# Attention and experts on one core: pairs of probability tiles added on VectorE before the row sums, and the normalisation cut in two

## The chip, the cores and the metric

One Trainium2 chip; the program runs on 1 of its cores. The metric is the device time of one execution in microseconds (us); lower is better. Times "before" are three runs of the kernel before.

## What is computed

The reference, cut to what matters here. B = 8 batches of 512 tokens, 512 channels, 16 heads of 32 columns, a context of 384 channels, 8 experts.

```python
# attention block
q = (layernorm(x) @ Wq + bq); k = ctx @ Wk + bk; v = ctx @ Wv + bv      # 16 heads of 32
attn = softmax(clip(q @ k.T * 32 ** -0.5, -1e4, 1e4))                   # [8, 16, 512, 512]
x = x + tanh(g_xattn) * ((attn @ v) @ Wo + bo)
# expert block: top-1 of 8 experts, capacity 768
x = x + tanh(g_ffn) * moe(layernorm(x), router_w, w1, b1, w2, b2)
```

## The kernel before

The kernel has two parts after one another: `attention` (up to about 1,050 us of the profiled execution) and `experts`. The change is in `attention` alone.

Heads are taken in groups of four: 4 groups in a batch, 32 in all. `q` and `k` of a group are stored as two float32r parts each, and stacked so that one matmul over 96 rows gives a score tile. The work goes in **steps** `s`, 512 of them (16 in a group: 4 heads by 4 tiles of 128 queries; 64 in a batch), and every engine has its own loop over `s`; they meet at semaphores. In step `s`

- TensorE computes score tile `s` (`score`, L554), in one of two banks. It waits until the row maximum of tile `s - 2` has been taken. Then it computes the transposed score tile of step `s - TURN` = `s - 22` (`turned_score`, L565), in one of two other banks; four such tiles (one for each head) make a key tile `n`.
- VectorE takes the row maximum of score tile `s` (`row_max`, L780). The maxima of a group are transposed, widened and written through DRAM into an extra row of the stacked `q`, so that the transposed scores come out with the maximum subtracted (fill "m", L754 to L759).
- ScalarE takes the exponential of the transposed tile, into `prob` (L682), a ring of `QUADS` = 3 key tiles of 128 x 4 x 512.
- GpSimd clips a whole key tile in place once its four exponentials are there (`clip`, L424).
- In every fourth step TensorE weighs key tile `n` (`weigh`, in step 4n + 30): four matmuls of `v` against the four heads' probabilities into the four 32-row strips of `att_bank` (L579), and four of a strip of ones against the same probabilities into `sum_bank` (L582). The latter give the row sums. Both accumulate over the four key tiles of a group. Each is in float32 and stands as two records in the profile.

```python
            def weigh(n):
                pe.wait_ge(clipped, n + 1)
...
                for j in range(HG):
                    last = pe.matmul(sum_bank[j * D:(j + 1) * D, :], ones[:, 0:D], prob[n % QUADS][:, j, :],
                                     start=(k == 0), stop=(k == T - 1))
                last.then_inc(weighed, 1)
```

After the fourth key tile of a group VectorE normalises (`normalise`, L784 to L792): transpose of `sum_bank`, reciprocal, transpose back, product with `att_bank` into `att`, which SyncE stores. All four instructions stand in one step, after that step's `row_max`.

Between these stand the **fills**: the projections `q`, `k`, `v` of coming groups and the transposes of the next batch's `x` and context `c`, in one of two banks `proj_bank`. The table `PLAN` says in which steps of a batch (0 to 63) TensorE computes the parts of a fill. In the step of its last part ScalarE reads the bank (the high part, L650), and VectorE, one step later, the low part (`low`, L763 to L768). The next batch's layer norm is on VectorE too: `layernorm_stats` in steps 9 to 12 of a batch (L702), `layernorm_sums` in 14, the deviation on GpSimd in 16 (`pool_rsqrt`) and on VectorE in 28 (L72 to L78), and the scaling of `xn` in 29 to 32 (L716).

Of the kernel before, what the change touches and what calls it, by code (L numbers as in the profile page):

```python
# [80 lines left out]
def attention(nc, keep, early, Wo, x, ctx_in, Wq, bq, Wk, bk, Wv, attn_dram, rows_dram):  # L81
# [27 lines left out]
    EXP_FLOOR = math.exp(-64.0)  # L109
    HALVES = ((0, 0), (0, 2), (1, 0), (1, 2))  # L110
# [5 lines left out]
    PLAN += [((s,), "x", c, 1) for c, s in enumerate((37, 39, 40, 41))] + [((s,), "c", c, 1) for c, s in enumerate((43, 44, 45))]  # L116
    PLAN += [((47, 48, 49), "q", 0, 1), ((51, 52, 53), "k", 0, 1), ((60, 61), "v", 0, 1)]
# [35 lines left out]
    def lows(i):  # L153
        return sum(1 for f in FILLS[:i + 1] if f[1] in BY_DVE + BY_BOTH)

# [9 lines left out]
    with ExitStack() as ctx:  # L165
# [99 lines left out]
        weighed = sem("weighed")  # L265
        norm = sem("norm")
# [53 lines left out]
        def _(sp):  # L320
# [63 lines left out]
            for s in range(-1, LAST):  # L384
                for i in at_step.get(s, []):
                    _, kind, n, b = FILLS[i]
                    if kind == "x" and n == CT - 1 and b + 1 < B:
                        sp.wait_ge(fill_full, i + 1)
                        sp.dma_start(xn[:], xr[b + 1]).then_inc(x_in, 16)
                    if kind == "c" and n == CKT - 1 and b + 1 < B:  # L390
                        sp.wait_ge(fill_full, i + 1)
                        sp.dma_start(cx[:], cr[b + 1]).then_inc(ctx_in_s, 16)
                    if kind == "m":
                        lay_shift(n)
                for i in write_at.get(s, []):
                    write_parts(i)
                for i in read_at.get(s, []):
                    stack(i)
                u = s - TURN - WEIGH - NORM - 1
                if 0 <= u < TILES and u % GT == GT - 1:  # L400
                    g = u // GT
                    sp.wait_ge(att_done, g + 1)
                    sp.dma_start(attn_dram[g], att[g % 2][:]).then_inc(att_out[g % 2], 16)
                for u in range(B):
                    if s == BASE + 16 * u + 32:
                        load_att(u)
                    if s == BASE + ((33, 52, 72)[u] if u < 3 else 16 * u + 39):
                        load_residual(u)
                    if s == BASE + 16 * u + 64:
                        store_x1(u)  # L410
# [6 lines left out]
        def _(pool):  # L417
# [24 lines left out]
            for s in range(LAST):  # L442
                if s % BT == 16 and s // BT + 1 < B:
                    deviation(s // BT + 1)
# [9 lines left out]
        def _(pe):  # L454
# [113 lines left out]
            def weigh(n):  # L568
# [8 lines left out]
                for j in range(HG):  # L577
                    h = g % CT * HG + j
                    pe.matmul(att_bank[j * D:(j + 1) * D, :], v[:, k, h * D:(h + 1) * D], prob[n % QUADS][:, j, :],  # L579
                              start=(k == 0), stop=(k == T - 1))  # L580
                for j in range(HG):
                    last = pe.matmul(sum_bank[j * D:(j + 1) * D, :], ones[:, 0:D], prob[n % QUADS][:, j, :],  # L582
                                     start=(k == 0), stop=(k == T - 1))
                last.then_inc(weighed, 1)

# [13 lines left out]
        def _(act):  # L599
# [73 lines left out]
            for s in range(-1, LAST):  # L673
                u = s - TURN
                if 0 <= u < TILES:
# [3 lines left out]
                    if j == 0 and n >= QUADS:  # L679
                        act.wait_ge(weighed, n - QUADS + 1)  # L680
# [17 lines left out]
        def _(dve):  # L698
# [83 lines left out]
            def normalise(g):  # L782
                dve.wait_ge(weighed, (g + 1) * T)
                dve.transpose(sumT[:], sum_bank[:]).then_inc(norm, 1)  # L784
                dve.wait_ge(norm, 3 * g + 1)
                dve.reciprocal(rinv[:], sumT[:].rearrange("p (q d) -> p q d", d=D)[:, :, 0]).then_inc(norm, 1)
                dve.wait_ge(norm, 3 * g + 2)
# [67 lines left out]
            for s in range(-1, LAST):  # L855
# [3 lines left out]
                if 0 <= u < TILES and u % GT == GT - 1:  # L859
                    normalise(u // GT)  # L860
# [14 lines left out]
                if 0 <= s and b < B:  # L875
                    if q in range(9, 9 + T):
                        layernorm_stats(b, q - 9)
                    if q == 14:
# [686 lines left out]
```

## Time and profile before

| | before |
|---|---|
| median of 3 runs | 1936.61 us (1935.03 to 1937.86) |
| the profiled execution's own time | 1935.74 us |
| its span | 1933.8 us |
| TensorE busy | 1798.7 us, 93% |
| VectorE busy | 1164.6 us, 60% |
| ScalarE busy | 752.9 us, 39% |
| GpSimd busy | 371.0 us, 19% |
| row maxima, VectorE L780 | 512, 687 ns each |
| ones strips, TensorE L582 | 1024 records (512 matmuls) |

The times are of one execution, recorded by the hardware profiler. Busy time of TensorE is modelled at its ends, since matmuls overlap; a matmul record can be longer than the distance to the next one. How long a block of matmuls takes is therefore read from the start of its first to the start of what follows. In the rows PE is TensorE, DVE VectorE, ACT ScalarE, POOL GpSimd.

### The profile page before, as it was taken

Reading aid. Unit: us, or ns where it says so; the run is one execution under the profiler, and the core shown is the slowest. Engines: PE = TensorE matmul, PEld = TensorE weight load, DVE = VectorE, ACT = ScalarE, POOL = GpSimd, SP = SyncE. Lnnn points to the kernel's source line nnn. Section 1 sums busy time; section 2 is a strip of 40 time slices with the busy share of each in tenths; the row PEclk is TensorE's granted clock in tenths of the full one; section 3 lists DMA queues with packets and bytes.
Section 4 is the critical chain, followed back from the end, with each engine's and each line's share of the span. In section 5 each row is a group of like instructions: output and inputs, shape, how many; then the busy total and the mean of one; then the engine's idle time right before and its main releaser. Section 6 shows DMA issues by size and latency. Waiting matters only on the chain. (4 is left out here: it accounts for less than half of the span.)

```text
span 1933.8 us, 27243 instructions
## 1 busy us (share of the span) xinstructions
PE 1798.7 (93%) x10349; PEld 1347.6 (70%) x10349; DVE 1164.6 (60%) x2041; ACT 752.9 (39%) x1425; POOL 371.0 (19%) x289
## 2 busy tenths in 40 slices
PE   3899999999999999999994899999999999999997
PEld 2555555555555555655773898998898988998995
DVE  3767666676767676587774644655384646566531
ACT  2254444444444444443331433432253423443320
POOL 1133322323233233223001011111111101111001
PEclk9899999999999999999995899999999999999999
DMA  6454544354545443444544552433252423433200
GB/s 212 132 137 132 148 117 133 107 144 121 158 121 143 117 130 84 129 129 133 170 150 115 176 182 79 138 108 126 66 160 77 138 75 113 126 117 126 89 22 33
DMA packets 127994, 237.43 MB, mean 123 GB/s; under 512 B 16712, under 2 KB 21448, under 8 KB 127825
## 3 DMA queue, kind: packets, MB, share of 16 engines
q1 hardware_dynamic: 120144, 214.36, 37.0%
q0 software_dynamic: 7712, 21.09, 3.5%
q8 instruction: 105, 1.72, 0.4%
q14 instruction: 33, 0.26, 0.0%
HBM read 176.35 MB, written 71.63 MB: 128 GB/s over the span
## 5 line engine op out<-in xcount | busy, mean ns | idle before, releaser
L780 DVE TENSOR_REDUCE top<-score_bank 128x1 f32<-128x512 f32 x512 | 347.5, 687 | 274.8 <-PE score_bank L554 274.4
L682 ACT ACTIVATE prob<-turn_bank 128x512 f32<-128x512 f32 x512 | 301.1, 597 | 401.7 <-PE turn_bank L565 401.0
L424 POOL TENSOR_SCALAR prob<-prob 128x2048 f32<-128x2048 f32 x128 | 244.2, 1908 | 589.0 <-ACT prob L682 589.0
L1300 ACT ACTIVATE gel<-up_bank,b1s 128x384 f32<-128x384 f32 x256 | 148.9, 582 | 437.4 <-PE up_bank L1167 437.3
L554 PE MATMUL score_bank<-ks,qs 96*128 96x512 f32 x512 | 232.8, 456 | 35.1 <-DVE top L780 20.7
L1399 DVE CAST hh<-gel 128x768 fp32r<-128x768 f32 x128 | 72.2, 564 | 261.7 <-ACT gel L1300 260.1
L554 PEld LDWEIGHTS score_bank<-ks,qs 96*128 96x128 f32 x512 | 98.6, 193 | 171.9 <-issue 103.9
L565 PE MATMUL turn_bank<-qs,ks 97*128 97x512 f32 x512 | 206.8, 404 | 1.5 <-DMA qs<-shift_dram 1.5
L1167 PE MATMUL up_bank<-gTh,w1l 128*128 128x256 f32 (+1 forms) x1024 | 181.6, 299 | 12.7 <-issue 12.5
L1167 PE MATMUL up_bank<-gTl,w1h 128*128 128x256 f32 (+1 forms) x1024 | 180.5, 298 | 0.0
L1167 PE MATMUL up_bank<-gTh,w1h 128*128 128x256 f32 (+1 forms) x1024 | 180.5, 298 | 0.0
L1167 PEld LDWEIGHTS up_bank<-gTh,w1l 128*128 128x128 f32 x1024 | 153.9, 189 | 16.7 <-issue 14.5
L1176 PE MATMUL ey_bank<-w2h,hl 128*128 128x512 f32 x576 | 160.0, 399 | 0.0
L1176 PE MATMUL ey_bank<-w2l,hh 128*128 128x512 f32 x576 | 157.7, 395 | 0.0
L1176 PE MATMUL ey_bank<-w2h,hh 128*128 128x512 f32 x576 | 157.7, 395 | 0.0
L1167 PEld LDWEIGHTS up_bank<-gTl,w1h 128*128 128x128 f32 x1024 | 152.6, 189 | 0.0
L1167 PEld LDWEIGHTS up_bank<-gTh,w1h 128*128 128x128 f32 x1024 | 152.4, 189 | 0.0
L1104 POOL DMA_INDIRECT out<-res,idx_s x48 | 47.5, 990 | 518.7 <-DVE res L1385 511.8
L579 PE MATMUL att_bank<-prob,v 128*32 128x512 f32 x1024 | 144.1, 636 | 0.0
L582 PE MATMUL sum_bank<-prob,ones 128*32 128x512 f32 x1024 | 138.7, 615 | 0.0
L1176 PEld LDWEIGHTS ey_bank<-w2l,hh 128*128 128x128 f32 x576 | 108.1, 188 | 26.3
L1176 PEld LDWEIGHTS ey_bank<-w2h,hh 128*128 128x128 f32 x576 | 108.1, 188 | 26.3
(238 smaller groups left out, 2419.1 us busy)
## 6 DMA issues: line engine op xcount, KB each, us to landing
w1s<-in_L_ffn_w SPq DMA_DIRECT2D x32, 1024.0 KB, 5.0
w2s<-in_L_ffn_w SPq DMA_DIRECT2D x32, 1024.0 KB, 5.2
qs<-parts_q SPq DMA_DIRECT2D x96, 256.0 KB, 4.0
ks<-parts_k SPq DMA_DIRECT2D x96, 256.0 KB, 4.8
xn<-in_x SPq DMA_DIRECT2D x8, 1024.0 KB, 6.3
parts_q<-qh SPq DMA_DIRECT2D x32, 256.0 KB, 2.1
parts_q<-ql SPq DMA_DIRECT2D x32, 256.0 KB, 2.2
parts_k<-kh SPq DMA_DIRECT2D x32, 256.0 KB, 2.8
```

The source lines that it names most:

```text
L424: pool.tensor_scalar(prob[n % QUADS][:], prob[n % QUADS][:], 1.0, EXP_FLOOR, ALU.min, ALU.max).then_inc(clipped, 1)
L554: pe.matmul(score_bank[s % 2][:], qs[g % SLOTS][0:R3, j, t * P:(t + 1) * P], ks[g % SLOTS][0:R3, j, :], start=True, stop=True).then_inc(sc ...
L565: pe.matmul(turn_bank[u % 2][:], ks[g % SLOTS][0:R3 + 1, j, k * P:(k + 1) * P], qs[g % SLOTS][0:R3 + 1, j, :], start=True, stop=True).then ...
L579: pe.matmul(att_bank[j * D:(j + 1) * D, :], v[:, k, h * D:(h + 1) * D], prob[n % QUADS][:, j, :], start=(k == 0), stop=(k == T - 1))
L582: last = pe.matmul(sum_bank[j * D:(j + 1) * D, :], ones[:, 0:D], prob[n % QUADS][:, j, :], start=(k == 0), stop=(k == T - 1))
L682: act.activation(prob[n % QUADS][:, j, :], turn_bank[u % 2][:], ACT.Exp).then_inc(exp_done, 1)
L780: dve.tensor_reduce(top[g % 2][:, n:n + 1], score_bank[s % 2][:], AX_X, ALU.max).then_inc(top_done, 1)
L1104: pool.indirect_dma_start(out, bass.IndirectOffsetOnAxis(ap=idx_s[:, k:k + 1], axis=0), res[:, k, :], None, bounds_check=N - 1, oob_is_err ...
L1167: last = pe.matmul(up_bank[n % 2][:, 0:width], w[:, k, f * P:(f + 1) * P], t[:, k, half * HALF:half * HALF + width], start=(i == 0 and k = ...
L1176: last = pe.matmul(y_bank[k][:], h[:, f, k * P:(k + 1) * P], w[:, f, :], start=(c == 0 and i == 0 and f == 0), stop=(c == CH - 1 and i == ...
L1300: act.activation(gel[f % 2][:, half * HALF:(half + 1) * HALF], up_bank[n % 2][:, 0:HALF], ACT.Gelu, bias=b1s[:, c * FT + f:c * FT + f + 1] ...
L1399: dve.tensor_copy(hh[s][:, f, :], gel[f % 2][:]).then_inc(hh_done, 1)
```

## The change

Of the four key tiles of a group, 0 and 1 make a pair, and 2 and 3 (`PAIRS = (0, 1)`). VectorE adds the second tile of a pair onto the first, in place, one head at a time (`add_pair`), in three steps: one head, two, one. TensorE runs the ones strips once for a pair, on the sum, in the weighing step of the second tile. The matmuls of `v` stay as they are, one block for each key tile. ScalarE's exponential into a `prob` tile now waits for the ones strips that read it (`summed`).

`normalise` is cut in two: `turn_sums` (transpose and reciprocal) in the step of before, the second transpose and the product one step later. In `PLAN`, the three transposes of the context go from steps 43, 44, 45 to 44, 45, 47, and the parts of `q` 0 and `k` 0 of the next batch from 47 to 49 and 51 to 53 to 48, 49, 51 and 52, 53, 55. The layer norm's statistics go from steps 9 to 12 to steps 14 to 17 of a batch, their sums from 14 to 18, the deviation on GpSimd from 16 to 20. SyncE stores `att` one step later.

```diff
+    PAIRS = (0, 1)
+    SUMS = T - len(PAIRS)
...
-    PLAN += [((s,), "x", c, 1) for c, s in enumerate((37, 39, 40, 41))] + [((s,), "c", c, 1) for c, s in enumerate((43, 44, 45))]
-    PLAN += [((47, 48, 49), "q", 0, 1), ((51, 52, 53), "k", 0, 1), ((60, 61), "v", 0, 1)]
+    PLAN += [((s,), "x", c, 1) for c, s in enumerate((37, 39, 40, 41))] + [((s,), "c", c, 1) for c, s in enumerate((44, 45, 47))]
+    PLAN += [((48, 49, 51), "q", 0, 1), ((52, 53, 55), "k", 0, 1), ((60, 61), "v", 0, 1)]
...
+    def in_pair(n):
+        return n % T // 2 in PAIRS
+
+    def sums_by(n):
+        k = n % T
+        return n // T * SUMS + k + 1 - sum(1 for p in PAIRS if 2 * p + 1 <= k)
+
+    def added_by(n):
+        return HG * (n // T * len(PAIRS) + sum(1 for p in PAIRS if 2 * p + 1 <= n % T))
...
-                if s % BT == 16 and s // BT + 1 < B:
+                if s % BT == 20 and s // BT + 1 < B:
                     deviation(s // BT + 1)
...
                 for j in range(HG):
                     h = g % CT * HG + j
-                    pe.matmul(att_bank[j * D:(j + 1) * D, :], v[:, k, h * D:(h + 1) * D], prob[n % QUADS][:, j, :],
-                              start=(k == 0), stop=(k == T - 1))
-                for j in range(HG):
-                    last = pe.matmul(sum_bank[j * D:(j + 1) * D, :], ones[:, 0:D], prob[n % QUADS][:, j, :],
+                    last = pe.matmul(att_bank[j * D:(j + 1) * D, :], v[:, k, h * D:(h + 1) * D], prob[n % QUADS][:, j, :],
                                      start=(k == 0), stop=(k == T - 1))
                 last.then_inc(weighed, 1)
+                if in_pair(n) and k % 2 == 0:
+                    return
+                source, first = prob[n % QUADS], k == 0
+                if in_pair(n):
+                    pe.wait_ge(added, added_by(n))
+                    source, first = prob[(n - 1) % QUADS], k == 1
+                for j in range(HG):
+                    last = pe.matmul(sum_bank[j * D:(j + 1) * D, :], ones[:, 0:D], source[:, j, :], start=first, stop=(k == T - 1))
+                last.then_inc(summed, 1)
...
-                        act.wait_ge(weighed, n - QUADS + 1)
+                        act.wait_ge(summed, sums_by(n - QUADS + 1 if in_pair(n - QUADS) and n % 2 == QUADS % 2 else n - QUADS))
...
-            def normalise(g):
-                dve.wait_ge(weighed, (g + 1) * T)
+            def add_pair(n, j):
+                if j == 0:
+                    dve.wait_ge(clipped, n + 2)
+                    dve.wait_ge(weighed, n + 1)
+                whole = prob[n % QUADS]
+                dve.tensor_tensor(whole[:, j, :], whole[:, j, :], prob[(n + 1) % QUADS][:, j, :], ALU.add).then_inc(added, 1)
+
+            def turn_sums(g):
+                dve.wait_ge(summed, (g + 1) * SUMS)
                 dve.transpose(sumT[:], sum_bank[:]).then_inc(norm, 1)
                 dve.wait_ge(norm, 3 * g + 1)
                 dve.reciprocal(rinv[:], sumT[:].rearrange("p (q d) -> p q d", d=D)[:, :, 0]).then_inc(norm, 1)
+
+            def normalise(g):
                 dve.wait_ge(norm, 3 * g + 2)
...
                 if 0 <= u < TILES and u % GT == GT - 1:
-                    normalise(u // GT)
+                    turn_sums(u // GT)
+                if 0 < u <= TILES and u % GT == 0:
+                    normalise(u // GT - 1)
+                n = (s - TURN - WEIGH - HG) // HG
+                if 0 <= n < TILES // HG and n % 2 == 0 and in_pair(n) and s - 4 * n - TURN - WEIGH - HG in (0, 1, 2):
+                    for j in ((0,), (1, 2), (3,))[s - 4 * n - TURN - WEIGH - HG]:
+                        add_pair(n, j)
...
-                    if q in range(9, 9 + T):
-                        layernorm_stats(b, q - 9)
-                    if q == 14:
+                    if q in range(14, 14 + T):
+                        layernorm_stats(b, q - 14)
+                    if q == 18:
                         layernorm_sums(b)
```

Below, L780, L702 and L707 of the kernel before are L800, L722 and L727 of the changed one; L784, L786, L788 and L792 are L811, L813, L817 and L821; L554, L565, L579 and L582 are L568, L579, L593 and L603; the additions are L807.

**TensorE, one pair.** The place is the end of the second group of the first batch (scores of slot `ks1`, then `ks2`). Before, one weighing of a first tile and what follows it:

```order
L554 MATMUL score_bank0<-ks1,qs1 128x512
L565 MATMUL turn_bank0<-qs0,ks0 128x512
L579 MATMUL att_bank<-prob0,v 32x512 x4
L582 MATMUL sum_bank<-prob0,ones 32x512 x4
L554 MATMUL score_bank1<-ks1,qs1 128x512
L565 MATMUL turn_bank1<-qs0,ks0 128x512
```

The same place in the changed kernel:

```order
L568 MATMUL score_bank0<-ks1,qs1 128x512
L579 MATMUL turn_bank0<-qs0,ks0 128x512
L593 MATMUL att_bank<-prob0,v 32x512 x4
L568 MATMUL score_bank1<-ks1,qs1 128x512
L579 MATMUL turn_bank1<-qs0,ks0 128x512
```

and the weighing of the second tile of that pair, four steps later:

```order
L568 MATMUL score_bank0<-ks2,qs2 128x512
L579 MATMUL turn_bank0<-qs0,ks0 128x512
L593 MATMUL att_bank<-prob1,v 32x512 x4
L603 MATMUL sum_bank<-prob0,ones 32x512 x4
L568 MATMUL score_bank1<-ks2,qs2 128x512
```

The ones strips of the first tile are gone; those of the second read `prob0`, which by then holds the sum, and stand behind the wait for its fourth addition.

**VectorE, the three steps of the additions** in the same place, with the next batch's statistics. Before:

```order
L780 TENSOR_REDUCE top0<-score_bank0 128x1
L707 BN_AGGR mv<-stats 128x2 x4
L780 TENSOR_REDUCE top0<-score_bank1 128x1
L780 TENSOR_REDUCE top1<-score_bank0 128x1
L780 TENSOR_REDUCE top1<-score_bank1 128x1
L780 TENSOR_REDUCE top1<-score_bank0 128x1
```

After:

```order
L722 BN_STATS stats<-xn 128x6
L800 TENSOR_REDUCE top0<-score_bank1 128x1
L807 TENSOR_TENSOR prob0<-prob0,prob1 128x512
L722 BN_STATS stats<-xn 128x6
L800 TENSOR_REDUCE top1<-score_bank0 128x1
L807 TENSOR_TENSOR prob0<-prob0,prob1 128x512 x2
L722 BN_STATS stats<-xn 128x6
L800 TENSOR_REDUCE top1<-score_bank1 128x1
L807 TENSOR_TENSOR prob0<-prob0,prob1 128x512
L722 BN_STATS stats<-xn 128x6
L800 TENSOR_REDUCE top1<-score_bank0 128x1
```

Four additions stand between the maxima of three steps, and in this place the four statistics, which stood some five steps earlier, stand among them.

**VectorE, the normalisation** of the group before that. Before:

```order
L780 TENSOR_REDUCE top0<-score_bank1 128x1
L784 STREAM_TRANSPOSE sumT<-sum_bank 128x512
L786 RECIPROCAL rinv<-sumT 128x16
L788 STREAM_TRANSPOSE rinvT<-rinv 128x512
L792 TENSOR_TENSOR att0<-att_bank,rinvT 128x512
L702 BN_STATS stats<-xn 128x6
```

After:

```order
L800 TENSOR_REDUCE top0<-score_bank1 128x1
L811 STREAM_TRANSPOSE sumT<-sum_bank 128x512
L813 RECIPROCAL rinv<-sumT 128x16
L800 TENSOR_REDUCE top0<-score_bank0 128x1
L817 STREAM_TRANSPOSE rinvT<-rinv 128x512
L821 TENSOR_TENSOR att0<-att_bank,rinvT 128x512
```

A row maximum now stands between the two halves.

## Rows read from the trace of the kernel before

**Rows 1.** The page: busy us, share of the span, instructions.

```profile
PE 1798.7 (93%) x10349; PEld 1347.6 (70%) x10349; DVE 1164.6 (60%) x2041; ACT 752.9 (39%) x1425; POOL 371.0 (19%) x289
```

**Rows 2.** Busy time by stretch: window, its length, engines' busy us, clock, DMA, GB/s.

```profile
448.18:551.35 103.17, 98.43 (x573) 57.25 (x572) 69.75 (x126) 48.51 (x94) 31.51 (x19) 0.98 0.47 131
522.00:530.00 8.00, 5.70 (x28) 2.42 (x27) 5.42 (x10) 2.67 (x8) 1.89 (x1) 0.79 0.49 165
```

**Rows 3.** Waits in 448.18:551.35: total us, times, longest.

```profile
DVE top L780 <- PE score_bank L554: 32.6, 37, 2.3
...
PE proj_bank L472 <- DVE cT L765: 2.3, 1, 2.3
...
PE score_bank L554 <- DVE top L780: 2.1, 4, 1.0
```

**Rows 4.** Timeline of two weighings: start us, us, engine, line, [idle before].

```profile
448.27 1.07 PE L579 MATMUL att_bank<-prob,v 128*32 128x512 f32 x8
449.15 1.04 PE L582 MATMUL sum_bank<-prob,ones 128*32 128x512 f32 x8
450.12 0.50 PE L554 MATMUL score_bank<-ks,qs 96*128 96x512 f32 x1
...
450.66 1.29 DVE L780 TENSOR_REDUCE top<-score_bank 128x1 f32<-128x512 f32 x2 [1.83 <-PE score_bank L554]
450.69 0.40 PE L554 MATMUL score_bank<-ks,qs 96*128 96x512 f32 x1
...
452.09 0.40 PE L554 MATMUL score_bank<-ks,qs 96*128 96x512 f32 x1
...
453.44 1.90 POOL L424 TENSOR_SCALAR prob<-prob 128x2048 f32<-128x2048 f32 x1 [4.75 <-ACT prob L682]
453.60 0.40 PE L554 MATMUL score_bank<-ks,qs 96*128 96x512 f32 x1
...
454.17 1.06 PE L579 MATMUL att_bank<-prob,v 128*32 128x512 f32 x8
...
455.05 1.04 PE L582 MATMUL sum_bank<-prob,ones 128*32 128x512 f32 x8
...
456.02 0.50 PE L554 MATMUL score_bank<-ks,qs 96*128 96x512 f32 x1
```

**Rows 5.** Timeline of steps with little but scores, up to a weighing's end.

```profile
542.67 2.57 DVE L780 TENSOR_REDUCE top<-score_bank 128x1 f32<-128x512 f32 x4 [1.29 <-PE score_bank L554]
...
543.41 0.50 PE L554 MATMUL score_bank<-ks,qs 96*128 96x512 f32 x1
...
544.01 0.50 PE L554 MATMUL score_bank<-ks,qs 96*128 96x512 f32 x1
...
544.87 1.89 POOL L424 TENSOR_SCALAR prob<-prob 128x2048 f32<-128x2048 f32 x1 [3.26 <-ACT prob L682]
...
546.52 0.50 PE L554 MATMUL score_bank<-ks,qs 96*128 96x512 f32 x1
```

**Rows 6.** Timeline: clips and VectorE's two-input instructions from SBUF, three places.

```profile
841.55 2.44 POOL L424 TENSOR_SCALAR prob<-prob 128x2048 f32<-128x2048 f32 x1 [4.05 <-ACT prob L682]
841.56 0.68 DVE L804 TENSOR_TENSOR xTl<-xn,xTh 128x512 fp32r<-128x512 f32 x1
...
873.57 1.89 POOL L424 TENSOR_SCALAR prob<-prob 128x2048 f32<-128x2048 f32 x1 [4.59 <-ACT prob L682]
873.64 2.36 DVE L804 TENSOR_TENSOR ks<-att_free,qs 128x512 fp32r<-128x512 f32 x1
...
976.47 1.88 DVE L804 TENSOR_TENSOR xTl<-xn,xTh 128x512 fp32r<-128x512 f32 x3
```

**Rows 7.** Timeline: the context transposes after a normalisation.

```profile
524.57 0.88 PE L472 MATMUL proj_bank<-ident,cx 128*128 128x128 f32 x4 [2.30 <-DVE cT L765]
...
525.10 0.78 PE L554 MATMUL score_bank<-ks,qs 96*128 96x512 f32 x1
...
529.07 0.50 PE L554 MATMUL score_bank<-ks,qs 96*128 96x512 f32 x1
```

More of the change, by code:

```diff
@@ L265, in attention @@
         weighed = sem("weighed")
+        added = sem("added")
+        summed = sem("summed")
         norm = sem("norm")
@@ L398, in _ @@
                     stack(i)
-                u = s - TURN - WEIGH - NORM - 1
+                u = s - TURN - WEIGH - NORM - 2
                 if 0 <= u < TILES and u % GT == GT - 1:
```

## The prediction

> **What bounds the kernel now.** I read the page's busy times first [rows 1]: TensorE 93%, VectorE 60%, GpSimd 19%. That average hides two programs. The experts' part after some 1,050 us is not touched. The change lies in the first 925 us, where attention runs, so I next took one whole batch of it, 64 steps, from its table by stage [rows 2]: of 103.17 us TensorE is busy 98.43, VectorE 69.75, GpSimd 31.51, and there are 8 such batches. The waits of the same stretch [rows 3] say who follows whom: VectorE waits 32.6 us for score tiles of TensorE, while TensorE waits only 2.1 us for VectorE's row maxima and 2.3 us for the low part of a transposed context tile. So TensorE sets the pace and VectorE has about 33 us of slack per batch, spread over the steps. The third view is the timeline of one stretch [rows 4], because slack helps only where it lies: a score tile can be written only when the maximum of the tile two steps before is taken, so VectorE may lag by about a step.
>
> **What is removed.** A weighing has an attention block (448.27) and a block of ones strips (449.15), and the next score starts at 450.12 [rows 4]. The ones block thus costs 0.97 us of TensorE; 455.05 to 456.02 says the same. One of two goes: 64 of 128, 64 x 0.97 = 62 us, or 7.8 us a batch. Nothing covers them, so this gain is real if nothing takes its place.
>
> **What is added.** 256 additions of 128x512 with both inputs in SBUF. The nearest rows are the subtractions of L804, also two SBUF inputs: three in a row took 1.88 us [rows 6], so about 0.60 each back to back and 0.68 alone. Per batch that is 32 x 0.60 = 19.2 us, and VectorE comes to 69.75 + 19.2 = 89 us of a batch that would be 95.4 us long: 93%. On average it still fits. But the additions are not spread: of every eight steps three carry 1, 2 and 1 of them, and TensorE's next ones block waits for the fourth.
>
> **The layout of one pair.** I set the new instructions into rows 4, a reduce and an addition at 0.60 each. The weighing without its ones block ends at 449.15 and the first score of the three steps follows; to keep the clock of the rows I leave that at 450.12 and subtract 0.97 at the end. VectorE: maximum 450.66 to 451.26, addition to 451.86, maximum to 452.46, two additions to 453.66, maximum to 454.26, and now the fourth addition. GpSimd's next clip (of the tile after the pair) starts at 453.44 in the rows and lasts 1.90.
>
> Whether they can run side by side is what decides. In rows 6 a clip starts at 873.57 and a subtraction with two SBUF inputs at 873.64; the subtraction takes 2.36 instead of 0.68 and ends 0.54 after the clip. At 841.56 the subtraction keeps its 0.68 and the clip beside it takes 2.44 instead of 1.89, that is 0.55 more. So one of the two stands still while the other runs, and the earlier wins. (The Trainium skill, "SBUF — State Buffer", section "Who interferes with whom", calls the second SBUF interface of VectorE and that of GpSimd one pair under an exclusive lock, held for the whole instruction; by that rule the sum below holds in full, and if the two only slowed each other it would go towards the faster rival. The trace agrees, with its 2.36 and 2.44.)
>
> So in the layout the clip waits for the third addition and runs 453.66 to 455.55, and the fourth addition ends at 456.09. TensorE has finished its attention block at 455.05 and would wait 1.1 us. Its whole queue stands behind that wait (scores, turned scores, projections), and VectorE and ScalarE wait for those. Net of the 0.97: **+0.15 us** for a plain pair, where TensorE has projections in two of the three steps. A batch has eight pairs:
> - three plain ones: 3 x 0.15 = 0.45.
> - two where the three steps hold little but scores [rows 5]. Layout: VectorE starts at 542.67, the fourth score waits until 544.6 for a maximum; the second addition ends at 545.07 with the clip (544.87) already waiting. Clip first: 546.96, third addition 547.5, maximum, fourth addition 548.7; addition first: 548.1. The ones block ends at 549.7 or 549.1 instead of 546.52, net of 0.97 that is +2.2 or +1.6. A third of a projection moves into one of them and covers some: I take 1.6 each, 3.2.
> - one that gets the four layer-norm statistics too, two of them (0.6 each) ahead of the fourth addition (order rows in the part on the change). In the layout of rows 4 the second addition ends at 453.66, the clip runs to 455.55, the third addition ends at 456.09, then a statistic, a maximum and the fourth addition, to 457.89. That is 2.9 after TensorE is ready at 455.05: +1.9.
> - two that hold the scaling of x, and the last context transpose. The trace has no layout of it. Lower end: a plain pair, 0.15; upper end: four additions and a clip, 2.4 + 1.89, all exposed, less 0.97: 3.3. Nearest is the middle, as VectorE is filled there but not in every step: 1.7 each, 3.4.
>
> Sum 8.95 us a batch lost, the 7.8 saved already in it.
>
> **The clock.** After 2.30 us without work TensorE's next score takes 0.78 instead of 0.50, and the step to 529.07 takes 3.97 against 2.42 [rows 4, 7]; the stretch's granted clock is 0.79 [rows 2]: it fell to the lower of its levels, 1.2 GHz, for a while. Price about 1.5 us. Three pairs come out with a wait of 2 us or more; I count half of them: +2.2 (ends 0 and 4.5).
>
> **What is given back.** That idle 2.30 us comes from the four instructions of a normalisation in one step, with the low part of a context tile queued behind them [rows 7]. The change spreads the four over two steps and the three transposes over more, so this stop and its clock loss should go: -3.8 us (upper end 0, if the additions in the next steps simply replace it). ScalarE's new wait (its first exponential of every second tile group waits for the sums of the same step) is costed at nothing: while it waits, TensorE is in that very block, and then has a score and a turned score (0.57, 450.12 to 450.69) ahead of the one that needs this exponential; without that cover it would be 0.1 us a pair. Nothing too for the deviation on GpSimd, four steps later (ten steps ahead of its use; were the statistics late, the next clip would queue behind it), and for the store of the result, one step later on SyncE's queue.
>
> **Sum**: 8.95 + 2.2 - 3.8 = 7.35 us a batch, x 8 = 59 us. The profiled execution took 1935.74 us (span 1933.8), 0.9 under the median of the runs, so 1935.7 + 59 = **1994 us**.
>
> **Rivals.**
> *The additions slip in beside the clips* (faster). For it: at 841.56 an addition-like row lost nothing, and in a step without lag the fourth addition would start about 0.2 us before the clip. Against: four additions and three maxima need 4.2 us from 450.66, so there is lag in every pair. Place and price: plain pairs -0.97 each, bare ones +0.45, the statistics' pair 0, the last two +0.5 each: -1.0, with the 3.8 given back -4.8 a batch, x 8 = -38: **1898 us**. It decides at 0.2 us: if VectorE reaches the fourth addition before ScalarE has ended the fourth exponential of its step.
> *The waits pile up and the clock falls in four pairs* (slower still). The two unknown pairs at 3.3 each add 3.2, the clock 4 x 1.5 = 6 in place of 2.2: 7.35 + 3.2 + 3.8 = 14.35 a batch, x 8: **2050 us**. For it: waits of 2.6 and 2.9 in the layouts, longer than the 2.30 that cost the clock. Against: one such drop a batch is all that the trace shows.
> *Gain and waits cancel*: half of the lag hidden, no clock loss: 8.95 / 2 - 3.8 = +0.7 a batch, **1941 us**, which is the edge of no change. That the change does not do what it says I exclude: 64 ones blocks are gone in the order of instructions.
>
> **Chances.** About 0.2% (3.9 us) is what a measurement can tell here. Forecast 1994, own range 1955 to 2030: 0.58. Piled up: 0.18. Cancelling: 0.08, more than half of it above the bound. Faster: 0.16. Hence faster 0.16, same 0.04, slower 0.80. The range goes from 1910 to 2040, which leaves out half of the faster case and half of the piled-up one.
>
> **What would show it.** In the profile after: 512 instead of 1024 rows of the ones strips; 256 additions whose mean is well over 0.68 us, with many at 1.5 to 2.5 that end 0.5 us after a clip; clips of 2.4; TensorE's waits for the additions at the ones block, 1 to 3 us each and some 64 of them, the longest where the statistics lie; the c transposes' 2.3 us gone; a batch of about 110 us. Wrong if the additions' mean is 0.7 and the waits at the ones block are under 0.5: then the time is under 1930. If the mean is high but the batch is near 103, the lag was hidden by more than a step, and my layout is what failed.

## The result and the profile after

The changed kernel took 2024.76 us (median of 4 runs, 2023.74 to 2029.53), the kernel before 1937.23 us (median of 4, 1935.03 to 1938.45): ratio 1.0458, 95% interval 1.0438 to 1.0477. It is **slower by 88 us**. The forecast was 1994 us in a range of 1910 to 2040. The profiled execution of the changed kernel took 2025.37 us, its span is 2023.3.

The page of the kernel after, busy us, share of the span and instructions, beside [rows 1]:

```profile
PE 1794.8 (89%) x9837; PEld 1356.5 (67%) x9837; DVE 1350.2 (67%) x2297; ACT 753.3 (37%) x1425; POOL 378.7 (19%) x289
```

and its groups of instructions (out<-in, count | busy us, mean ns | idle before, and what ended most of it):

```profile
L438 POOL TENSOR_SCALAR prob<-prob 128x2048 f32<-128x2048 f32 x128 | 252.3, 1971 | 636.4 <-ACT prob L702 636.4
L807 DVE TENSOR_TENSOR prob<-prob 128x512 f32<-128x512 f32 x256 | 209.8, 841 | 0.0
L603 PE MATMUL sum_bank<-prob,ones 128*32 128x512 f32 x512 | 74.3, 655 | 62.1 <-DVE prob L807 62.0
```

TensorE has 512 matmul records fewer and is busy only 3.9 us less. The 256 additions take 841 ns on average, where an undisturbed one takes 0.68 us. VectorE is never idle before one: each stands in a queue.

The fifth batch, as in [rows 2], and a stretch of it (window, length, busy us of PE, PEld, DVE, ACT, POOL, clock, DMA, GB/s):

```profile
490.02:606.12 116.10, 98.59 (x510) 57.72 (x509) 93.54 (x159) 48.59 (x95) 32.66 (x18) 0.93 0.42 117
500.00:510.00 10.00, 8.24 (x39) 3.48 (x39) 6.88 (x11) 3.54 (x7) 3.48 (x2) 0.84 0.68 189
```

It is 12.93 us longer than before. TensorE's idle time went from 103.17 - 98.43 = 4.74 to 17.51 us, and its busy time stayed (98.43, 98.59) although 63 of its rows are gone. What they saved was eaten, for the most part, by a clock of 0.93 instead of 0.98: 98.59 x 0.05 / 0.98 is 5.0 us, where the strips had 7.8. TensorE's waits in that batch (total us, times, longest), beside [rows 3]:

```profile
PE sum_bank L603 <- DVE prob L807: 8.5, 6, 2.7
PE proj_bank L496 <- DVE cT L785: 3.3, 1, 3.3
PE proj_bank L486 <- DVE xTl L783: 1.7, 1, 1.7
PE score_bank L568 <- DVE top L800: 1.7, 1, 1.7
```

So only half of the idle time stands at the new wait. The rest is at other places, where TensorE needs something else of VectorE that is now queued behind additions. Three places of the timeline show the three kinds (start us, us, engine, line, [idle before]). First the pair with the statistics:

```profile
517.59 2.98 DVE L807 TENSOR_TENSOR prob<-prob 128x512 f32<-128x512 f32 x2
517.96 2.07 POOL L438 TENSOR_SCALAR prob<-prob 128x2048 f32<-128x2048 f32 x1 [3.19 <-ACT prob L702]
...
518.68 1.06 PE L593 MATMUL att_bank<-prob,v 128*32 128x512 f32 x8
...
521.68 0.68 DVE L807 TENSOR_TENSOR prob<-prob 128x512 f32<-128x512 f32 x1
...
522.42 1.06 PE L603 MATMUL sum_bank<-prob,ones 128*32 128x512 f32 x8 [2.67 <-DVE prob L807]
```

Two additions start at 517.59 and a clip 0.37 us later. They take 2.98 us instead of 1.28: the second stands still until the clip has ended at 520.03. Then come a statistic, a maximum and the fourth addition, and TensorE waits 2.67 us. The prediction's layout gave 2.9 for this pair. Next a pair with little but scores and a projection around it:

```profile
504.22 1.07 PE L593 MATMUL att_bank<-prob,v 128*32 128x512 f32 x8
504.31 2.02 POOL L438 TENSOR_SCALAR prob<-prob 128x2048 f32<-128x2048 f32 x1 [2.85 <-ACT prob L702]
...
505.75 1.12 DVE L807 TENSOR_TENSOR prob<-prob 128x512 f32<-128x512 f32 x1
...
506.93 1.93 PE L603 MATMUL sum_bank<-prob,ones 128*32 128x512 f32 x8 [1.64 <-DVE prob L807]
...
508.79 0.80 PE L568 MATMUL score_bank<-ks,qs 96*128 96x512 f32 x1
```

After 1.64 us without work the ones strips take 1.93 us instead of 1.04, and the score 0.80 instead of 0.50; the granted clock of 500 to 510 is 0.84, so it was at the lower level, 1.2 GHz, for part of it. Last, the context transposes, the stop that the change was forecast to remove:

```profile
576.99 1.29 DVE L807 TENSOR_TENSOR prob<-prob 128x512 f32<-128x512 f32 x2
578.19 0.69 DVE L785 TENSOR_TENSOR cT<-proj_bank,cT 128x512 fp32r<-128x512 f32 x1
...
578.94 2.07 PE L496 MATMUL proj_bank<-xTh,wql 128*128 128x512 f32 x4 [3.28 <-DVE cT L785]
```

The low part of the last context tile stood behind the normalisation before; now it stands behind three additions (one ahead at 575.79). TensorE waits 3.28 us at `q` 0, where it waited 2.30 at the transposes [rows 7], and its clock falls again: these four projections take 2.07 us.

### The profile page after: what moved, and what is told of

Same layout as the page of the kernel before. It is cut to its first block and busy times, and to the rows that moved or that the text cites. A ratio compares the mean times of both kernels' runs of the same rounds, so it can differ in the third digit from the quotient of the medians.

```text
span 2023.3 us, 26539 instructions
## 1 busy us (share of the span) xinstructions
PE 1794.8 (89%) x9837; PEld 1356.5 (67%) x9837; DVE 1350.2 (67%) x2297; ACT 753.3 (37%) x1425; POOL 378.7 (19%) x289
## 5 line engine op out<-in xcount | busy, mean ns | idle before, releaser
L702 ACT ACTIVATE prob<-turn_bank 128x512 f32<-128x512 f32 x512 | 301.4, 597 | 483.3 <-PE turn_bank L579 241.9
L800 DVE TENSOR_REDUCE top<-score_bank 128x1 f32<-128x512 f32 x512 | 347.8, 683 | 180.3 <-PE score_bank L568 179.9
L438 POOL TENSOR_SCALAR prob<-prob 128x2048 f32<-128x2048 f32 x128 | 252.3, 1971 | 636.4 <-ACT prob L702 636.4
L568 PE MATMUL score_bank<-ks,qs 96*128 96x512 f32 x512 | 235.6, 462 | 34.4 <-DVE top L800 17.5
L579 PE MATMUL turn_bank<-qs,ks 97*128 97x512 f32 x512 | 216.1, 422 | 2.4 <-DMA qs<-shift_dram 2.4
L568 PEld LDWEIGHTS score_bank<-ks,qs 96*128 96x128 f32 x512 | 102.0, 200 | 169.8 <-DVE top L800 110.0
L807 DVE TENSOR_TENSOR prob<-prob 128x512 f32<-128x512 f32 x256 | 209.8, 841 | 0.0
L593 PE MATMUL att_bank<-prob,v 128*32 128x512 f32 x1024 | 144.2, 636 | 8.9 <-DVE att L821 8.8
L603 PE MATMUL sum_bank<-prob,ones 128*32 128x512 f32 x512 | 74.3, 655 | 62.1 <-DVE prob L807 62.0
```

Source lines behind the costliest of these rows:

```text
L438: pool.tensor_scalar(prob[n % QUADS][:], prob[n % QUADS][:], 1.0, EXP_FLOOR, ALU.min, ALU.max).then_inc(clipped, 1)
L568: pe.matmul(score_bank[s % 2][:], qs[g % SLOTS][0:R3, j, t * P:(t + 1) * P], ks[g % SLOTS][0:R3, j, :], start=True, stop=True).then_inc(sc ...
L579: pe.matmul(turn_bank[u % 2][:], ks[g % SLOTS][0:R3 + 1, j, k * P:(k + 1) * P], qs[g % SLOTS][0:R3 + 1, j, :], start=True, stop=True).then ...
L593: last = pe.matmul(att_bank[j * D:(j + 1) * D, :], v[:, k, h * D:(h + 1) * D], prob[n % QUADS][:, j, :], start=(k == 0), stop=(k == T - 1))
L702: act.activation(prob[n % QUADS][:, j, :], turn_bank[u % 2][:], ACT.Exp).then_inc(exp_done, 1)
L800: dve.tensor_reduce(top[g % 2][:, n:n + 1], score_bank[s % 2][:], AX_X, ALU.max).then_inc(top_done, 1)
```

## The experiments

Each median is of 4 runs (`e9` 6, `e6` 10). The kernel before gave 1935 us beside them (medians 1934.55 to 1935.81). Diffs are against the changed kernel unless said. `e2` and `e12` compute wrong row sums, and by that also save some 10 to 16 us in the experts' part; their times are not to be set against the others without that (see under `e2`).

| run | median us | ratio to before, 95% |
|---|---|---|
| e1_moves_alone | 1914.57 | 0.9872 to 0.9908 |
| e9_moves_stats_back | 1915.93 | 0.9882 to 0.9919 |
| e11_normalise_split_only | 1914.48 | 0.9881 to 0.9921 |
| e2_no_additions | 1890.66 | 0.9746 to 0.9792 |
| e12_no_additions_old_plan | 1878.1 | 0.9674 to 0.9734 |
| e6_before_memset | 1935.05 | 0.9981 to 1.0008 |
| e10_aside_memset | 1951.28 | 1.0052 to 1.0112 |
| e8_one_pair | 1968.72 | 1.0154 to 1.0191 |
| e5_change_memset | 1970.41 | 1.0138 to 1.0189 |
| e3_additions_aside | 1972.55 | 1.0159 to 1.0213 |
| e4_statistics_back | 2006.12 | 1.0346 to 1.0403 |
| e7_gate_open | 2021.51 | 1.0416 to 1.0462 |

### The moved steps alone

```diff
-    PAIRS = (0, 1)
+    PAIRS = ()
```

> No additions, ones strips for every key tile as before; what is left of the change are the moved steps (normalisation in two parts, context transposes, q 0 and k 0, statistics, the deviation). Theory (the additions cost, the moves give back): 1905 to 1932 us, the 2.3 us stop at the context transposes gone. Rival (the moves themselves hurt, since the statistics and the normalisation now lie in worse steps): over 1945 us.

1914.57 us: the moved steps and the split normalisation give 21 us. The batch that is fifth (window, length, busy, clock) and the place of the old stop:

```profile
441.70:541.40 99.70, 96.34 (x574) 57.05 (x573) 69.13 (x127) 48.13 (x95) 31.52 (x18) 1.00 0.49 136
```

```profile
513.09 1.06 PE L593 MATMUL att_bank<-prob,v 128*32 128x512 f32 x8 [0.70 <-DVE att L821]
...
517.79 1.20 PE L496 MATMUL proj_bank<-xTh,wql 128*128 128x512 f32 x4 [1.22 <-DVE cT L785]
```

99.70 us against 103.17, the clock at its upper level throughout, and waits of 0.70 and 1.22 in place of one of 2.30. That is 3.5 us a batch; the prediction had 3.8. How much of it is that stop, the next runs say.

### Which of the moves it is

`e9` puts the statistics back to steps 9 to 12 (sums 14, deviation 16), without additions; `e11` puts the transposes, `q` 0 and `k` 0 back.

```diff
-    PAIRS = (0, 1)
+    PAIRS = ()
...
-                    if q in range(14, 14 + T):
-                        layernorm_stats(b, q - 14)
+                    if q in range(9, 9 + T):
+                        layernorm_stats(b, q - 9)
```

> No addition of pairs (as e1_moves_alone, 1914.6 us), and the statistics put back to steps 9 to 12, the sums to 14 and the deviation to 16. Theory: their place costs only beside additions (19 us between the changed kernel and e4), so this takes 1908 to 1915 us. Rival: the place costs by itself, since their sweeps lie beside the clips wherever they are: below 1905 us.

```diff
-    PAIRS = (0, 1)
+    PAIRS = ()
...
-    PLAN += [((s,), "x", c, 1) for c, s in enumerate((37, 39, 40, 41))] + [((s,), "c", c, 1) for c, s in enumerate((44, 45, 47))]
-    PLAN += [((48, 49, 51), "q", 0, 1), ((52, 53, 55), "k", 0, 1), ((60, 61), "v", 0, 1)]
+    PLAN += [((s,), "x", c, 1) for c, s in enumerate((37, 39, 40, 41))] + [((s,), "c", c, 1) for c, s in enumerate((43, 44, 45))]
+    PLAN += [((47, 48, 49), "q", 0, 1), ((51, 52, 53), "k", 0, 1), ((60, 61), "v", 0, 1)]
```

> No addition of pairs, and the context transposes and the projections' q0 and k0 at the steps of the kernel before; the normalisation in two parts and the statistics stay as changed. If the 21 us that the moves gave come from the transposes' and projections' new steps, 1925 us or more; if from the split normalisation, 1920 us or less.

1915.93 and 1914.48 us, the first a microsecond over what was expected: put back singly, neither the place of the statistics nor that of the transposes and projections makes a measurable difference while nothing is added. What `e1`, `e9` and `e11` have in common is the normalisation in two parts, with the store of its result one step later. It is the likely source of the 21 us, by elimination: no run has it with both of the others at their old places.

TensorE's waits in 45 to 1010 us fit. Before, then `e11`, then `e1`:

```profile
PE score_bank L554 <- DVE top L780: 20.7, 34, 2.6
PE proj_bank L472 <- DVE cT L765: 16.1, 7, 2.3
```

```profile
PE score_bank L568 <- DVE top L800: 7.3, 11, 0.8
PE proj_bank L486 <- DVE cT L785: 14.8, 7, 2.1
```

```profile
PE score_bank L568 <- DVE top L800: 9.8, 19, 1.1
PE proj_bank L496 <- DVE cT L785: 8.5, 7, 1.2
PE att_bank L593 <- DVE att L821: 6.0, 9, 0.7
```

In `e11` the stop at the transposes is still there, 2.1 us in each of seven batches, and yet its time is that of `e1`. What went is the waiting for row maxima, 20.7 to 7.3 us. The later transposes of `e1` shorten the stop from 14.8 to 8.5 us, and TensorE waits 6.0 us for the normalisation's product instead (1.1 in `e11`).

### The strips saved, nothing added

```diff
-                    pe.wait_ge(added, added_by(n))
...
-                    for j in ((0,), (1, 2), (3,))[s - 4 * n - TURN - WEIGH - HG]:
-                        add_pair(n, j)
+                    pass
```

> The additions are left out (the row sums miss the second tile of each pair), the ones strips run once for a pair, nothing waits for an addition. It measures the gain that the change is after. Theory: 62 us from the ones strips and up to 30 from the moves, 1850 to 1880 us. Rival (TensorE's saved block is filled by a wait for something else, so that even free additions would gain little): over 1905 us.

1890.66 us, 24 us under `e1` and between the two theories. But not all of it is the strips. The last ones strips of attention, in `e1` and in `e2`:

```profile
898.77 1.04 PE L603 MATMUL sum_bank<-prob,ones 128*32 128x512 f32 x8
```

```profile
889.17 1.04 PE L602 MATMUL sum_bank<-prob,ones 128*32 128x512 f32 x8
```

Attention ends only 9.6 us earlier. The rest lies behind it, where the edit changes nothing: from there to the span's end it is 1014.6 us in `e1` and 998.7 in `e2`. With wrong row sums tokens go to other experts, and the program leaves out the tiles that an expert does not fill. One of the three groups of matmuls that show it, in `e1` and in `e2`:

```profile
L1211 PE MATMUL ey_bank<-w2h,hl 128*128 128x512 f32 x576 | 159.9, 399 | 0.0
```

```profile
L1209 PE MATMUL ey_bank<-w2h,hl 128*128 128x512 f32 x560 | 155.5, 399 | 0.0
```

The three have 48 rows and 13 us of busy time less. `e12` has 560 too; all other runs with wrong sums (`e3`, `e7`, `e10`) have 576, as the changed kernel. So the blocks that the prediction put at 62 us gave about 10 with nothing added. The fifth batch agrees (1.2 us under `e1`'s 99.70, x 8 = 9.6):

```profile
435.00:533.50 98.50, 91.64 (x510) 55.58 (x509) 69.19 (x126) 48.55 (x94) 31.55 (x18) 0.98 0.49 137
```

Busy time fell by 4.7 us, 0.59 a block instead of 0.97, at a lower clock (0.98 for 1.00), and the idle time rose from 3.36 to 6.86: TensorE got ahead and waited for others. One such place is the end of a group; the clock falls behind it:

```profile
428.32 2.11 SPq L352 DMA_DIRECT2D ks<-parts_k  x3
...
434.39 0.47 PE L568 MATMUL score_bank<-ks,qs 96*128 96x512 f32 x1 [1.54 <-issue]
...
434.97 1.91 PE L496 MATMUL proj_bank<-xTh,wql 128*128 128x512 f32 x4
...
436.68 0.63 PE L568 MATMUL score_bank<-ks,qs 96*128 96x512 f32 x1
```

By the program the first score of a group waits for these three loads of `ks`. They are issued over 2.11 us from 428.32 and take 4.3 us from issue to landing (median); the trace has the landing of the last at 434.30, 0.09 us before the score starts. The row names no releaser ("issue"), but these loads are what ends the wait. TensorE got there before them.

`e12` is `e2` with the transposes, `q` 0 and `k` 0 at their old steps (the plan's lines as in `e11`).

> As e2_no_additions (second tile of every pair left out of the sums, no addition, strips once per pair; 1890.7 us), with the context transposes, q0 and k0 at the steps of the kernel before. If the later place of k0 and q0 is what keeps the saved strips from showing at the batches' starts, 1880 us or less; if TensorE then waits for the maxima and the normalisation wherever those stand, 1888 to 1900 us.

1878.1 us: 12.6 us of the missing gain were the later steps of the transposes, `q` 0 and `k` 0, which cost nothing while TensorE has the strips to do (`e1` against `e11`). In 45 to 1010 us the waits for "issue" at the scores fell from 17.3 to 9.8 us. Attention's last ones strips start at 875.07 us here and at 898.39 in `e11`: with the old plan the strips are worth 23 us, not 62. The rest of the difference was not followed further.

### The additions as mere load on VectorE

Here 52 of the 64 pairs are added on other data (`wo`, into a tile that is free at the time), TensorE does not wait for them and the ones strips read the first tile alone; in addition a memset of half the size stands in for the clip of those 104 tiles.

```diff
+                if n < 104:
+                    pool.memset(att_free[:, 2:4, :], 0.0).then_inc(clipped, 1)
+                    return
...
+                    if n >= 104:
+                        pe.wait_ge(added, added_by(n))
...
+                if n < 104:
+                    dve.tensor_tensor(att_free[:, j % 2, :], wo[:, j, :], wo[:, (j + 1) % HG, :], ALU.add).then_inc(added, 1)
```

> Additions aside (as in the third experiment, TensorE doesn't wait for them) and a memset of half the size in place of the clip: VectorE's load alone, without the exclusion. If the exclusion made most of the 82 us between no additions and additions aside: 1890 to 1920 us. If it is the plain 0.6 us of each addition in front of the row maxima: 1940 to 1970 us.

1951.28 us, with no lock and, but for the last 12 pairs, no wait at the ones strips. Of the 61 us over `e2` some 16 are the experts' part of `e2`; in attention, whose last ones strips start at 934.30 us against 889.17, the load costs 45. The additions are undisturbed, 682 ns (the group's row; in this kernel they are L819, and the numbers of other lines are a few higher too):

```profile
L819 DVE TENSOR_TENSOR att_free<-wo 128x512 f32<-128x512 f32 x208 | 137.7, 682 | 0.0
```

TensorE's waits of `e10` in 45 to 1010 us say where the load comes out:

```profile
PE proj_bank L500 <- DVE cT L790: 22.8, 7, 3.3
...
PE proj_bank L490 <- DVE xTl L788: 12.1, 7, 1.7
```

In `e2` the same two are 10.2 and 1.7 us. So seven times 3.3 and seven times 1.7: the low parts of the context and of `x` stand behind additions in VectorE's queue. The 3.28 us that the changed kernel shows at 578.94 is this, and owes nothing to the clip or to the new wait. The two waits explain 23 of the 45 us directly. The clock's share in the rest was not separated.

### With the clip, without the wait

```diff
+                    if n >= 104:
+                        pe.wait_ge(added, added_by(n))
...
+                if n < 104:
+                    dve.tensor_tensor(att_free[:, j, :], wo[:, j, :], wo[:, (j + 1) % HG, :], ALU.add).then_inc(added, 1)
```

> For 52 of the 64 pairs the additions work on tiles that nobody else uses (same shape, same steps, both inputs in SBUF), and TensorE does not wait for them; the ones strips read the first tile alone. The load on VectorE and its collisions with the clips stay, the wait at the ones block goes. If the wait at the ones block is what costs: within 25 us of the kernel without additions, under 1905 us. If VectorE's lag itself holds TensorE up through the row maxima: 1950 to 2010 us.

```profile
L813 DVE TENSOR_TENSOR att_free<-wo 128x512 f32<-128x512 f32 x208 | 168.5, 831 | 0.0
```

1972.55 us, 21 more than with the memset, and the same 208 additions take 831 instead of 682 ns: 31 us more of VectorE's time. The additions do not touch the clip's data here, and their waits for finished clips are the same in both kernels, so it is the two engines' access to SBUF.

### With the wait, without the clip

The changed kernel as it is, but for a memset of 128x2048 in place of the clip of the first 104 tiles; and the same edit in the kernel before, as control.

```diff
+                if n < 104:
+                    pool.wait_ge(clipped, n)
+                    pool.memset(att_free[:], 0.0).then_inc(clipped, 1)
+                    return
```

> The changed kernel, but GpSimd's clip of the first 104 key tiles is replaced by a memset of the same size on an idle tile (the clipping is left out there), so GpSimd reads nothing from SBUF while the additions run. If the mutual exclusion of clip and addition is what makes the fourth addition late: the additions fall to 0.68 us, TensorE's wait at the ones block to under 0.3 us a pair, and the time to 1900 to 1940 us. If VectorE is simply too full in the three steps: 1965 us or more, with waits at the ones block kept.

> The kernel before with the same memset in place of the clips of the first 104 key tiles: the control. Both theories: 1925 to 1940 us, as the clip is off the path, less at most one wait of a layer-norm instruction of 1 us a batch. Below 1920 us the clip itself would cost the kernel before.

```profile
L440 POOL MEMSET att_free<- 128x2048 f32 x104 | 187.9, 1807 | 477.7 <-ACT prob L706 477.7
L811 DVE TENSOR_TENSOR prob<-prob 128x512 f32<-128x512 f32 x256 | 172.5, 694 | 0.3 <-PE att_bank L597 0.3
```

1970.41 us against 2024.76: 54 us for a GpSimd instruction that only writes, in 104 of the 128 tiles, while the memset is nearly as long as the undisturbed clip (1.81 us, 1.89). The expectation of 1900 to 1940 us missed: the load of the section before remains. The control does not move (1935.05). The additions are back at 694 ns, and TensorE's idle time at the ones strips falls from 62.0 to 30.5 us (waits of `e5`, 45 to 1010 us):

```profile
PE sum_bank L607 <- DVE prob L811: 30.5, 26, 2.2
```

By the lock is meant that a clip and an addition do not run side by side. **It is worth 54 us where TensorE waits for the sum and 21 where it does not**, and the wait is worth 52 us with the lock (2024.8 - 1972.6) and 19 without (1970.4 - 1951.3). Together they cost 73 (2024.8 - 1951.3), more than the 40 of the two alone. The two memsets differ in length, 0.95 and 1.81 us, so these differences hold that too, and they are for 52 of the 64 pairs.

### ScalarE's new wait

As `e3`, but TensorE waits for the additions; the strips read the second tile, and the exponential of every second tile waits for the weighing of `v` alone and no longer for the sum.

```diff
-                    source, first = prob[(n - 1) % QUADS], k == 1
+                    source, first = prob[(n if n < 104 else n - 1) % QUADS], k == 1
...
+                        if n % 2 == QUADS % 2 and n < 104:
+                            act.wait_ge(weighed, n - QUADS + 1)
```

> The additions of the first 52 pairs work aside, TensorE still waits for them, but its ones strips read the second tile, so that ScalarE's exponential into the first tile needs only the attention block of before. It takes away the wait of ScalarE for the sums of the same step (239 us in the trace of the change) and nothing else. If that wait is covered, as the prediction costed it: 2015 to 2026 us. If it delays the turned scores behind it: under 2005 us.

2021.51 us, 3 under the changed kernel, with intervals that overlap (1.0416 to 1.0462 and 1.0438 to 1.0477). ScalarE's idle time that ended with the ones strips, 239.0 us in the changed kernel, shrinks to 35.2, and its idle time for turned scores grows from 241.9 to 437.5: while ScalarE waited, TensorE was itself at that block. TensorE's wait for the additions alone (`e7` against `e3`) is 49 us.

### The statistics' place, and one pair

```diff
-                    if q in range(14, 14 + T):
-                        layernorm_stats(b, q - 14)
+                    if q in range(9, 9 + T):
+                        layernorm_stats(b, q - 9)
```

> The changed kernel with the layer norm's statistics back in steps 9 to 12, their sums in 14 and the deviation in 16. The layout says that the statistics cost their pair 1.8 us more than a plain pair in 7 batches, and a clock drop: 2000 to 2016 us. Rival (the additions fill VectorE wherever the statistics lie, so that it is a zero sum): 2020 to 2030 us.

2006.12 us, 19 less than the changed kernel; without additions the same move is worth nothing (`e9`). In the fifth batch above the wait of 2.67 us belongs to it. `e8` is `e4` with one pair of each group, half of the additions and half of the saved strips:

```diff
-    PAIRS = (0, 1)
+    PAIRS = (0,)
```

> Only the first pair of each key group is added (half of the additions, half of the saved strips), statistics back at steps 9 to 12. Half way between the moves alone (1914.6) and e4 (2006.1) would be 1960 us: 1950 to 1970 us if each pair costs the same. If one pair fits in VectorE's slack and only the second is too much, 1930 us or less.

1968.72 us: 53 over `e9` for the first pair of a group, 37 more for the second, each with its saved strips in it. The price is not a threshold that a smaller dose would stay under. The first pair's ones strips cost only 17.7 us of idle TensorE in all (51.1 in `e4`), while the wait at the context's low part is there in full, as in the changed kernel; the one at `x` is the second pair's (12.1 us in `e4`, 1.7 here). TensorE's waits of `e8`, 45 to 1010 us:

```profile
PE proj_bank L496 <- DVE cT L785: 22.9, 7, 3.3
...
PE sum_bank L603 <- DVE prob L807: 17.7, 21, 1.4
...
PE proj_bank L486 <- DVE xTl L783: 1.7, 7, 0.2
```

## Why the prediction came out as it did

The sign was right, and so was the mechanism that it counted on: additions held by clips, and TensorE waiting for the sum. The size was a third short: +59 us forecast, +88 measured; a full batch +7.35 forecast, +12.93 measured (fifth). That the sum came that near is in part luck, since its terms missed in opposite directions: the waits at the ones strips were put twice too high, the gain from the saved strips several times too high, and the stop that was to go grew. Point by point, in us per batch:

| term | forecast | fifth batch |
|---|---|---|
| TensorE idle at the ones strips (8.95 + 7.8) | +16.75 | +8.5 |
| TensorE idle elsewhere (the old stop) | -2.3 | +4.27 (17.51 - 4.74 - 8.5) |
| TensorE busy: strips -7.8, clock +2.2 - 1.5 | -7.1 | +0.16 |
| sum | +7.35 | +12.93 |

- **The ones blocks, 62 us, "real if nothing takes its place".** This missed. By themselves they gave about 10 us in attention (`e2`), 23 with the old plan (`e12`): TensorE gets ahead of the maxima and of the loads of the next group, and part of the gain goes into new stops. Of the 6.6 us a batch that are missing in `e2` (7.8 - 1.2), 3.5 are idle time and about 1.8 the clock (91.64 x 0.02); the rest stays open.
- **The additions beside the clips.** Right: the layout of the statistics' pair (2.9 forecast, 2.67 measured), the additions that end with the clip, the loser held for the rest of the winner's time. The Trainium skill, "SBUF — State Buffer", section "Who interferes with whom", has a VectorE instruction with two SBUF inputs contend with a GpSimd one that reads SBUF, and not with one that only writes it; the runs agree on both halves (831 and 682 ns). But "many at 1.5 to 2.5" was too much: 45 of the 256 additions are longer than 0.75 us, 25 of them longer than 1.5, and the 45 carry 40.4 us above 0.68. "The earlier wins" is not safe at a near tie: at 841.55 [rows 6] the clip's row starts 0.01 us before the subtraction's, and the clip is the one that was held.
- **The waits at the ones strips, "some 64".** 45 waits with 62.0 us, 0.7 to 2.7 us each, 7.75 a batch. The sum had twice that, 16.75. Its layouts had a full queue in every pair. Two slips inside it are small: the plain pair's wait is 456.09 - 455.05 = 1.04 and not 1.1 us, and the pair with the statistics comes in seven batches, not eight, as does the stop of the next point.
- **What is given back, -3.8.** This is the term that failed outright. Alone its number held (`e1`, 3.5 a batch), but not for its reason: `e11` keeps the stop at the transposes (2.12 us) and the slow matmuls behind it (the four take 1.12 us instead of 0.60) and is as fast, with fewer waits for row maxima. Under the additions the stop at the context tile did not go but grew, from 2.30 to 3.28 us, and one of 1.73 us came at the transposes of `x`. The prediction named this case as its upper end 0 and did not take it; the additions' plain place in VectorE's queue (`e10`) is enough for it.
- **The clock, +2.2.** About 5.0, from four falls. The prediction counted only waits at the ones strips; the stops at the low parts bring it down too. The slow stretches of the fifth batch start at about 507, 524, 565 and 578 us. At full clock (busy time by granted clock) the busy time went from 96.5 to 91.7 us, 4.8 less, where the strips had 7.8; from `e1` to `e2` it is 6.5. Each clock is read to two digits, which is 0.5 us; the rest stays open.
- **ScalarE's wait, the deviation, the store at nothing.** Nothing large in them: 3 us at most for the first (`e7`), and the other two are part of `e1` and `e9`.
- **The statistics, +1.9 with a clock loss.** 19 us in all, 2.7 for each of seven batches, and only beside additions (`e4`, `e9`).
- **The faster rival, 1898 us.** Its condition, additions that do not stand still beside a clip, was tried, on 104 of 128 tiles: 1970.4 us (`e5`). The price was wrong by some 70 us: it counted the saved strips in full (62 us, where 10 to 23 came with nothing added) and left out the low parts that wait behind additions (23 us). The slower rival's 2050 had a right part, the clock's falls in several places of a batch.

## What to carry to other kernels

Work put on an engine with slack costs what stands behind it in that engine's queue. Go through every result of that engine that the bound engine waits for (here low parts, maxima, normalisation), not only the new one; VectorE's 33 us of slack a batch did not hide 19 us of additions. The saved work of the bound engine is worth its full time only if its other inputs can come earlier too. When a change bundles parts, time the small ones alone: the normalisation in two parts, without any addition, takes 1914.5 us (`e11`, which keeps the statistics' new place), 1% less than the kernel before and 5.4% less than the changed one. And where an experiment makes the results wrong, see whether they steer work elsewhere: compare the counts of instructions in the part that was not touched.

## What the runs showed that was not expected

- A GpSimd memset and VectorE additions leave each other alone: additions 682 to 694 ns, memsets 953 and 1807 ns. With a clip in the memset's place the additions average 831 to 841 ns, and a clip once took 3.53 us instead of 1.89.
- The two costs of one addition (held by a clip, waited for by TensorE) do more than add: 21 and 19 us alone, 73 together.
- The clock does not only fall behind the longest waits. After 2.67 us of idle time the ones strips still took 1.06 us (522.42), and only the projections at 524.15 were slow, 1.91; after 1.64 us they took 1.93 at once (506.93). A price per wait, as the prediction had, is a rough measure.
